# First pipeline of a two-layer kernel: next batch's norm before this batch's splits, larger stores, five Q slots, value bias in PSUM

**Profile.** How to read it: one execution, slowest core, us unless ns; L and a number is a source line. 1 busy time by engine, 2 the same in 40 slices (tenths; PEclk the granted TensorE clock), 3 DMA queues, 4 the chain that set the end, 5 groups by cost and what they waited for, 6 DMA issues and landing times. The chain is left out here.

```text
span 4723.9 us, 93743 instructions
## 1 busy us (share of the span) xinstructions
PE 4224.1 (89%) x31657; PEld 1769.3 (37%) x31657; DVE 3951.2 (84%) x4470; ACT 3687.0 (78%) x4730; POOL 740.5 (16%) x735
## 2 busy tenths in 40 slices
PE   4899999999999999999999998567999999999988
PEld 2233333333333333333333332353555555555455
DVE  5899999999999999999999999635666666666677
ACT  6899999999999999999999999224444444444466
POOL 1100000000000000000000000223454444444410
PEclk7999999999999999999999999587999999999999
DMA  7311111111111111111111110230000000000000
GB/s 225 106 36 39 31 34 39 35 29 39 37 28 39 39 30 35 39 32 33 39 36 29 39 38 15 82 108 4 3 3 3 2 4 3 3 2 3 16 8 12
DMA packets 82163, 162.65 MB, mean 34 GB/s; under 512 B 18116, under 2 KB 39584, under 8 KB 75332
## 3 DMA queue, kind: packets, MB, share of 16 engines
q1 hardware_dynamic: 79956, 156.38, 14.2%
q0 software_dynamic: 2048, 4.21, 0.3%
HBM read 124.77 MB, written 39.96 MB: 35 GB/s over the span
## 5 line engine op out<-in xcount | busy, mean ns | idle before, releaser
L680 ACT ACTIVATE wave<-ps_steps 128x1024 f32<-128x1024 f32 x2560 | 2489.2, 1461 | 0.9 <-PE ps_steps L636 0.9
L718 DVE SCALAR_TENSOR_TENSOR acc<-wave,acur,acc 128x2048 f32<-128x2048 f32 x1024 | 2410.1, 2354 | 49.5 <-ACT wave L680 13.4
L636 PE MATMUL ps_steps<-mrow,kneg 52*128 52x512 bf16 x5120 | 993.4, 385 | 50.9 <-ACT wave L680 50.9
L636 PE MATMUL ps_steps<-mrow,kst 52*128 52x512 bf16 x5120 | 972.6, 377 | 0.0
L636 PE MATMUL ps_steps<-qst,kneg 52*128 52x512 bf16 x5120 | 972.5, 377 | 0.0
L636 PE MATMUL ps_steps<-qst,kst 52*128 52x512 bf16 x5120 | 972.0, 376 | 0.0
L1555 ACT ACTIVATE pr<-ps_s,nb 128x640 f32<-128x640 f32 (+7 forms) x512 | 375.2, 737 | 547.6 <-DVE nb L1603 546.4
L1579 POOL TENSOR_TENSOR pr<-pr,ri 128x640 f32<-128x640 f32 (+7 forms) x512 | 577.7, 1146 | 664.0 <-DVE ri L1608 663.2
L1603 DVE TENSOR_REDUCE nb<-ps_s 128x1 f32<-128x640 f32 (+7 forms) x512 | 364.2, 753 | 372.8 <-PE ps_s L1438 372.8
L636 PEld LDWEIGHTS ps_steps<-mrow,kneg 52*128 52x128 bf16 x5120 | 245.2, 93 | 1042.4 <-ACT wave L680 1024.5
L668 ACT ACTIVATE wt<-acc 128x2048 f32<-128x2048 f32 x257 | 605.0, 2354 | 3.3 <-DVE acc L718 3.3
(11 more groups left out here) (260 smaller groups left out, 2926.5 us busy)
## 6 DMA issues: line engine op xcount, KB each, us to landing
qst<-qs SPq DMA_DIRECT2D x128, 240.0 KB
qst<-qs SPq DMA_DIRECT2D x128, 160.0 KB
qs<-qp SPq DMA_DIRECT2D x60, 256.0 KB, 3.8
qst<-qs SPq DMA_DIRECT2D x128, 80.0 KB
w<-in_w SPq DMA_DIRECT2D x32, 256.0 KB, 3.1
ks<-kp SPq DMA_DIRECT2D x24, 256.0 KB, 3.6
kst<-ks SPq DMA_DIRECT2D x128, 48.0 KB
kneg<-ks SPq DMA_DIRECT2D x128, 48.0 KB
```

The costliest lines, as they stand in the source:

```text
L636: last = nc.tensor.matmul(ps[:, slot[m], a, :], k, q, start=start, stop=stop, skip_group_check=True)
L680: nc.scalar.activation(wave[:, f, qh, :, :], ps[:, slot[m], :, :], ACT.Sin, scale=TURN).then_inc(sines, 1)
L718: nc.vector.scalar_tensor_tensor(out=total, in0=wave[:, f], scalar=acur[:, w, f:f + 1], in1=total, op0=ALU.mult, op1=ALU.add).then_inc(sum ...
```

**Old kernel.**

| what | value |
|---|---|
| median of 3 executions | 4719.23 us (4718.80 to 4728.09) |
| profiled execution: its time / span | 4725.88 us / 4723.9 us |
| mean granted clock of TensorE | 0.963 |
| PE busy | 4224.1 us (89%) |
| VectorE busy | 3951.2 us (84%) |
| ScalarE busy | 3687.0 us (78%) |
| GpSimd busy | 740.5 us (16%) |
| DMA, bytes and mean rate | 162.65 MB, 34 GB/s |
| stores `qs<-qp` | 60 of 256 KB |
| stores `ks<-kp` | 24 of 256 KB |

**Reference program.**

```python
mod = (_silu(L0_c) @ L0_wmod).reshape(4, 6, 1, -1)        # sa, ca, ga, sb, cb, gb
h = _layernorm(x) * (1 + ca) + sa
q, k, v = h @ Wq.T + bq, h @ Wk.T + bk, h @ Wv.T + bv     # 16 heads of 8
sim = (q @ k.T) / sqrt(8) / (abs(temperature) + 0.1)
scores = sum(alpha[f] * sin(2 * pi * sim / freq[f] + phi[f]) for f in range(5))
w = sigmoid(scores); w = w / (w.sum(-1) + 1e-10)
x = x + ga * layernorm(w @ v @ Wo.T + bo) * gamma + beta  # shortened
```

**Change tried.** In `stage_pre`, ScalarE computes the next batch's norm and modulation ahead of the later splits of this batch, and VectorE the statistics for it one batch earlier. Q has five slots, K two. `QS` and `KS` are laid out so that one DMA stores all parts of a frequency or a K. The phase rows are written for one batch (and head 0 once more) instead of four. One sixth of the broadcast `bc` is loaded in `stage_pre`, the rest at the start of `stage_scores0`. The value bias goes into PSUM as a product with ones, and ScalarE writes V into `v9` itself, where GpSimd added the bias before. The clearing of `pv` moves into the end of `stage_pre`. The diff, cut to its core:

```diff
-    NQ, NRES = 4, 3
+    NQ, NRES = NF, 3
             def put_k(b):
                 sp.wait_ge(kneg_d, b + 1)
-                for part in range(6):
-                    sp.dma_start(g.KS[H0 * b:H0 * (b + 1), part], kp[:, part, :]).then_inc(k_out, 16)
+                sp.dma_start(g.KS[H0 * b:H0 * (b + 1)].rearrange("h d r n -> (h d) r n"), kp[:, b % 2]).then_inc(k_out, 16)
             def put_q(m):
                 sp.wait_ge(lo_d, m + 1)
-                for part in range(3):
-                    sp.dma_start(g.QS[H0 * b:H0 * (b + 1), part, :, f, :], qp[:, m % NQ, part, :]).then_inc(q_out[m % NQ], 16)
+                sp.dma_start(g.QS[H0 * b:H0 * (b + 1), :, :, f, :].rearrange("h d r n -> (h d) r n"), qp[:, m % NQ]).then_inc(
+                    q_out[m % NQ], 16)
...
-            for b in range(B):
-                sp.dma_start(g.PH[H0 * b:H0 * (b + 1)].rearrange("h f r n -> (h f) r n"), phr[:]).then_inc(ph_out, 16)
+            sp.dma_start(g.PH[0:H0].rearrange("h f r n -> (h f) r n"), phr[:]).then_inc(ph_out, 16)
+            sp.dma_start(g.PH[H0], phr[0:NF]).then_inc(ph_out, 16)
...
                 put_q(NF * b)
+                put_q(NF * b + 1)
                 put_k(b)
...
-                    sp.dma_start(g.bc[:].rearrange("p j b d -> p (j b d)"), g.BCD.to_broadcast([P, 6 * B * D])).then_inc(bc_in, 16)
+                    sp.dma_start(g.bc[:, 1].rearrange("p b d -> p (b d)"), g.BCD[:, B * D:2 * B * D].to_broadcast([P, B * D])).then_inc(bc_in, 16)
... (TensorE)
+                for k in range(2):
+                    nc.tensor.matmul(psv[:, k, :], g.ones[0:1, :], bv[:].rearrange("p t d -> p (t d)"), start=True, stop=False,
+                                     skip_group_check=True)
                 for t in range(TB):
                     last = nc.tensor.matmul(psv[:, t // 4, P * (t % 4):P * (t % 4 + 1)], hT[:, P * t:P * (t + 1)], w[:, 2, :],
-                                            start=True, stop=True)
+                                            start=False, stop=True, skip_group_check=True)
... (ScalarE)
             modulate(0)
+            sqrt(1)
             for b in range(B):
                 m = NF * b
                 k_part(b, 0, k_mm, b + 1, khi)
                 hi(m)
                 hi(m + 1)
                 k_part(b, 1, ksub, 2 * b + 1, kmid)
                 mid(m)
+                if b + 1 < B:
+                    norm(b + 1)
                 hi(m + 2)
                 k_part(b, 2, ksub, 2 * b + 2, klo)
                 mid(m + 1)
                 copy_v(b)
                 if b + 1 < B:
-                    sqrt(b + 1)
+                    modulate(b + 1)
+                if b + 2 < B:
+                    sqrt(b + 2)
                 hi(m + 3)
                 mid(m + 2)
-                if b + 1 < B:
-                    norm(b + 1)
                 hi(m + 4)
                 mid(m + 3)
-                if b + 1 < B:
-                    modulate(b + 1)
                 mid(m + 4)
... (GpSimd)
-            for b in range(B):
-                pool.wait_ge(v_copied, b + 1)
-                nc.gpsimd.tensor_tensor(g.v9[:, H0 * b:H0 * (b + 1), :, 0:HD0].rearrange("p h t d -> p t h d"),
-                                        vtok[:].rearrange("p t (h d) -> p t h d", h=H0), bias, ALU.add).then_inc(v_stacked, 1)
... (stage_scores0, SyncE)
+            sp.dma_start(g.bc[:, 2:6].rearrange("p j b d -> p (j b d)"),
+                         g.BCD[:, 2 * B * D:].to_broadcast([P, 4 * B * D])).then_inc(tables_in, 16)
+            sp.dma_start(g.bc[:, 0].rearrange("p b d -> p (b d)"), g.BCD[:, 0:B * D].to_broadcast([P, B * D])).then_inc(tables_in, 16)
... (stage_scores0, TensorE; the same products now end stage_pre)
-            for r in range(0, P, 32):
-                last = nc.tensor.matmul(pv[r:r + 32, :], vcur[:, BODY - 1, 0, :], g.bc[:, 0], start=True, stop=True,
-                                        skip_group_check=True)
-            last.then_inc(pv_cleared, 1)
... (build)
-        g.KS = dram("ks", [NBH, 6, HD0, L], BF16)
-        g.QS = dram("qs", [NBH, 3, HD0, NF, L], BF16)
-        g.PH = dram("phd", [NBH, NF, 4, L], BF16)
+        g.KS = dram("ks", [NBH, HD0, 6, L], BF16)
+        g.QS = dram("qs", [NBH, HD0, 3, NF, L], BF16)
+        g.PH = dram("phd", [H0 + 1, NF, 4, L], BF16)
```

More of the change, by code:

```diff
@@ L68, in two, with load_head @@
     return sems(nc, g, name + "_even", name + "_odd")
-def load_head(sp, g, w, n):
+def load_head(sp, g, w, n, h):
     for top in (0, P // 2):
@@ L75, in load_head @@
             sp.dma_start(g.qst[top + lo:top + lo + k * HD0, w, :, :],
-                         g.QS[n, 0:k].rearrange("k d f n -> (k d) f n")).then_inc(g.stack_in[w], 16)
+                         g.QS[n, :, 0:k].rearrange("d k f n -> k d (f n)")).then_inc(g.stack_in[w], 16)
         sp.dma_start(g.qst[top + KROWS:top + SROWS, w, :, :],
-                     g.PH[n].rearrange("f r n -> r f n")).then_inc(g.stack_in[w], 16)
+                     g.PH[h].rearrange("f r n -> r f n")).then_inc(g.stack_in[w], 16)
         for lo, k, part in ((0, 3, 0), (3 * HD0, 2, 1), (5 * HD0, 1, 2)):
             sp.dma_start(g.kst[top + lo:top + lo + k * HD0, w, :],
-                         g.KS[n, part:part + 1].to_broadcast([k, HD0, L])).then_inc(g.stack_in[w], 16)
+                         g.KS[n, :, part].rearrange("(o d) n -> o d n", o=1).to_broadcast([k, HD0, L])).then_inc(g.stack_in[w], 16)
             sp.dma_start(g.kneg[top + lo:top + lo + k * HD0, w, :],
-                         g.KS[n, part + 3:part + 4].to_broadcast([k, HD0, L])).then_inc(g.stack_in[w], 16)
+                         g.KS[n, :, part + 3].rearrange("(o d) n -> o d n", o=1).to_broadcast([k, HD0, L])).then_inc(g.stack_in[w], 16)
 def stage_pre(nc, g):
-    NQ, NRES = 4, 3
+    NQ, NRES = NF, 3
     with ExitStack() as ctx:
@@ L112, in stage_pre @@
                 "cols_done", "cols_turned", "rows_moved", "rows_out", "bc_in", "stats", "aggr", "veps", "root", "rinv", "shifted",
[L113 to L114 removed]
+                "normed", "turned", "moved", "q_mm", "k_mm", "v_mm", "q_copied", "v_copied", "khi", "ksub", "kmid",
+                "klo", "kneg", "hi_d", "res_d", "mid_d", "lo_d", "ph_out", "sum_mm", "rows_set", "ones_set", "pv_cleared")])
         x_in = sems(nc, g, *["p_x_in%d" % b for b in range(B)])
@@ L140, in _ @@
             load_x(1)
-            sp.dma_start(bv[:], g.src["bv0"].to_broadcast([P, D])).then_inc(late_in, 16)
+            sp.dma_start(bv[:], g.src["bv0"].rearrange("p (o d) -> p o d", o=1).to_broadcast([1, 4, D])).then_inc(w_in, 16)
             sp.wait_ge(rows_set, 2)
             sp.wait_ge(phases, 10)
-            for b in range(B):
-                sp.dma_start(g.PH[H0 * b:H0 * (b + 1)].rearrange("h f r n -> (h f) r n"), phr[:]).then_inc(ph_out, 16)
-                if b < 2:
-                    load_x(b + 2)
+            load_x(2)
+            sp.dma_start(g.PH[0:H0].rearrange("h f r n -> (h f) r n"), phr[:]).then_inc(ph_out, 16)
+            sp.dma_start(g.PH[H0], phr[0:NF]).then_inc(ph_out, 16)
+            load_x(3)
             sp.dma_start(g.alpha[:], g.src["alpha_d"].to_broadcast([P, NBH * NF])).then_inc(late_in, 16)
@@ L161, in put_q @@
                 sp.wait_ge(lo_d, m + 1)
-                for part in range(3):
-                    sp.dma_start(g.QS[H0 * b:H0 * (b + 1), part, :, f, :], qp[:, m % NQ, part, :]).then_inc(q_out[m % NQ], 16)
+                sp.dma_start(g.QS[H0 * b:H0 * (b + 1), :, :, f, :].rearrange("h d r n -> (h d) r n"), qp[:, m % NQ]).then_inc(
+                    q_out[m % NQ], 16)
             for b in range(B):
                 put_q(NF * b)
+                put_q(NF * b + 1)
                 put_k(b)
-                for f in range(1, NF):
+                for f in range(2, NF):
                     put_q(NF * b + f)
@@ L174, in _ @@
                     sp.wait_ge(rows_out, 16)
-                    sp.dma_start(g.bc[:].rearrange("p j b d -> p (j b d)"), g.BCD.to_broadcast([P, 6 * B * D])).then_inc(bc_in, 16)
-                    sp.wait_ge(ph_out, 16 * B)
-                    sp.wait_ge(k_out, 96)
+                    sp.dma_start(g.bc[:, 1].rearrange("p b d -> p (b d)"), g.BCD[:, B * D:2 * B * D].to_broadcast([P, B * D])).then_inc(bc_in, 16)
+                    sp.wait_ge(ph_out, 32)
+                    sp.wait_ge(k_out, 16)
                     for k in range(NQ):
-                        sp.wait_ge(q_out[k], 48 * len(range(k, NF, NQ)))
+                        sp.wait_ge(q_out[k], 16 * len(range(k, NF, NQ)))
                     sp.wait_ge(g.stacks_set, 2)
-                    load_head(sp, g, 0, 0)
+                    load_head(sp, g, 0, 0, 0)
             sp.wait_ge(bc_in, 16)
-            sp.wait_ge(late_in, 16 * 4)
+            sp.wait_ge(late_in, 16 * NLATE)
         @block.tensor
@@ L221, in project, with less @@
                     pe.wait_ge(mod_d, 3)
+                for k in range(2):
```

(113 more changed lines are left out.)

10 lines of the change are left out of this document (3 added, 7 removed).

**After the run.** The kernel needs nearly the same time, 0.45% less.

| what | before | changed |
|---|---|---|
| median, of 11 executions each | 4726.16 us | 4705.03 us |
| lowest to highest | 4718.80 to 4734.76 | 4698.00 to 4714.05 |
| changed / before, 95% interval | | 0.9955 (0.9947 to 0.9964) |
| profiled execution, span | 4723.9 us | 4712.2 us |
| first K part of batch 3 starts | 107.00 us | 85.27 us |

The kernel is 21 us faster (17 to 25 by the interval), where 27.5 us was forecast. In the profiled pair the gain is already there at the head loop's first sine (18.6 us) and still there behind the loop (17.5 us). What comes later is the same work, and there the profiled pair gives some of it back: its spans differ by 11.7 us.

A forecast was written before the change was run, and what follows sets the result against it. ScalarE bounds the head loop, which keeps its work; the gain comes before it. Batches 21 to 22 us, tail 4 to 5, loop's start 1 to 2: 4719.2 - 27.5, about 4691.5 us, range 4682 to 4703.

The forecast's parts named there:

- The time of a batch: Before the head loop: roughly 21 us a batch instead of 26 to 31, saving 21 to 22 us over three batches.
- 13 splits and copies: ScalarE's work in a batch: 13 of about 1 us each, plus 3.2 for the norm and 1.5 for the moves.
- The bias products: PE, ahead of the second K part's product: four passes at about 0.9 us, of which 1 to 2 us may show.
- 1 us of waiting: ScalarE in each batch: about 1 us of its wait for PE was still to be left.
- the fifth slot: Q slots before the head loop: it removes ScalarE's 4.84 us wait, counted within the 21 to 22 us of the batches.
- The tail: Stage's end: three larger stores replace nine of twelve, three go ahead of the K store, GpSimd's adds leave; 4 to 5 us.
- The head loop's start: Start of the head loop: it loses the clearing products and waits on less, saving 1 to 2 us.
- The DMA as the limit: Batch stores of 5.5 MB take 16.7 us at 330 GB/s, leaving little air, so more than 33 us gain is unlikely.
- The fear that head 1's load would stall the loop: Head loop: larger stores, delayed broadcast and table copies hold up that load; about 4730 us, called unlikely (slower by over 0.2%: 0.02).

**Why the prediction was right in its direction and wrong in size and range.**

**The main cause.** The new order brings the last batch forward by 21.7 us (its first K part starts at 85.27 us instead of 107.00). But 13.0 us of waits for Q slots in that batch let only 18.6 us reach the head loop (first sine at 118.35 instead of 136.92), and the kernel gains 21 us by the medians. The waits come from the load of head 0's stacks, which SyncE issues for 12.9 us in front of batch 2's stores, and whose Q rows have 3 or 2 as outermost dimension in the new layout. With the load behind the last store there was no such wait at all. In the traces, the new order and the rest of the change have about equal parts in the 18.6 us: with the old order put back and all else as changed, the first sine came at 127.29 us, 9.6 us earlier than before, and the new order adds 8.9. The kernel's times do not separate the two (4712.72 us with the old order, ratio to before 0.9965 with an interval of 0.9951 to 0.9979).

The 18.6 us add up from the two traces: 21.7 from the batches, 1.9 from shorter splits in the last batch, 6.9 from the tail and 1.0 from the loop's start, less 13.0 of new waits.

**The time of a batch: right, by terms that offset each other.** It was put at about 21 us instead of 26 to 31, because the norm and both moves of the next batch come ahead of five splits, which then run while PE projects. Measured: 20.5 to 20.6 us. With ScalarE's and VectorE's old order put back, all else as changed, it was 27.3. The 21 to 22 us forecast over three batches were 21.7. The terms fit less well. 13 splits and copies were counted, and there are 14 (three K parts, ten Q parts, V). The bias products were counted as four passes at 0.9 us, of which 1 to 2 us may show; they took 1.98 us together, and from batch 1 on ScalarE's splits wait for PE at no point, where 1 us of waiting was to be left beside them. In its place ScalarE waits 1.54 us for VectorE's copy of Q and 0.72 us for a remainder between two first K parts, which no term had.

**The Q slots in the last batch: the step that failed.** The prediction said that the fifth slot removes the 4.84 us wait for a slot, and it put waits for slots at nothing. It removed the wait only at the old pace: with the old order and five slots there was none. In the changed kernel the waits are 13.0 us, 9.6 of them for the same store as before, batch 2's first. Slots hide a store's time to land, and that time had not been looked at again: this store took 14.7 us from issue to landing, and was issued 8.7 us after its part was ready (81.31 for 72.6), because the load stood first in SyncE's order. ScalarE now asks for the slot at 86.36 us, 6.9 us earlier than at 93.24 before, and so runs into the same load in the same place. Four runs split the 13.0 us. Loading the Q rows part by part (8 rows a DMA) left 8.3 us. Issuing the load from GpSimd left 4.3, both together 5.2. Issuing it last left none.

**The layout: not seen.** The prediction read the new layout as larger stores only. Used alone in the kernel before, it raised the slot wait from 4.84 to 11.20 us, put the first sine at 142.26 us instead of 136.92, and made the kernel slower by 0.12% (0.02% to 0.22%). The loads' outermost dimension had become 3 or 2.

**The tail: a right mechanism, sized too small.** Fewer stores at the end and no GpSimd adds were put at 4 to 5 us. ScalarE's wait for the barrier behind its last split shrank from 9.64 to 2.71 us, so by 6.9. Seen from batch 3's first K part the stretch to the first sine still grew, from 29.9 to 33.1 us, as the slot waits fall into it; with the old order, where no slot is waited for, it was 21.2.

**The head loop's start: 1 to 2 us forecast, about nothing found.** From the last stage's barrier to the first sine it is 2.6 us instead of 3.65 (115.73 to 118.35, 133.27 to 136.92). The first six sines then take 6.66 us instead of 5.44. PE's granted clock is still at 0.5, which is 1.2 GHz, for its first ten pairs of products there, which take up to 0.63 us a pair instead of 0.38; in the kernel before, only the first three pairs behind the clearing products are slow. That the missing clearing products are the reason was not tested.

**The DMA as the limit.** The prediction used the 16.7 us that a batch's stores take at 330 GB/s only as a reason why more than 33 us was unlikely. The gain stayed below that, but the transfers should have been a term of the sum. The stores alone did fit: with the load out of the way there was no wait, and they took 7.9 us at most to land. The stores and the load together did not.

**The range.** 4682 to 4703 us rested on three executions of the kernel before with a median of 4719.23 us; eleven gave 4726.16. The gain forecast was 27.5 us, the measured one 21, and the time of 4705.03 lies 2 us above the range. Of the 13.5 us between 4691.5 (4719.2 less 27.5 is 4691.7) and 4705.03, 6.9 are this shift of the starting time and 6.4 the smaller gain. That the gain missed by so little is partly luck: 13.0 us of waits were overlooked, and the tail and the last batch's splits gave 4 us more than was counted. The fear that head 1's load would stall the loop did not come true: the loop took 2816.9 us instead of 2815.8.

What stays open: what makes the last 4 to 5 us of the wait. Bytes are one candidate, though 2.7 and 3.4 us of them fall where the DMA engines are only 56% and 65% busy. The small K loads are another, which have 3 or 2 as their outermost dimension before and after the change. This was not tried. Nor was GpSimd's own queue told apart from the order of issues, and no run put the clearing products back at the loop's start.

**What to carry to other kernels.**

When a stage is made faster, go again through every transfer that was free in it: here a load in the middle of the stage, which cost no wait at 27.3 us a batch, took back 12 of 21 us at 20.6. For each buffer slot, compare the time until its reuse with the time from the part's readiness to the landing of its store, queue included, and not with the store's own length. When a DRAM layout is changed for the sake of the stores, read the access patterns of its loads too: here 8 rows outermost instead of 3 or 2 took 4.7 us off a wait.

**What the runs showed of the hardware.**

- DMAs with 3 or 2 as the outermost dimension hold up large ones behind them. In the changed kernel 81 to 88 us moved 167 GB/s at a DMA share of 0.43, with two stores of 768 KB issued at 81.3 and 82.0. With 8 rows outermost the same stretch moved 348 GB/s at 0.93. From 74 to 81 us, while SyncE issues only the load, the share is 0.23 and 0.48. The Trainium skill ("DMA: Bandwidth & Descriptors", "Why a DMA increments its semaphore by 16 and not by 1") says that the slowest dimension of both sides sets how many engines take part. The measured shares agree with that, but no row here counts the engines of one DMA.
- The same page of the Trainium skill, section "Issuing engines are not separate DMA queues", says that starting DMAs from several engines saves only the initiation on the sequencer, usually small beside the DMA. Here that part was not small: SyncE issued for 12.9 us, with the load on GpSimd the store went out at 72.8 instead of 81.3 us, and the wait fell from 13.0 to 4.3 us.
- SyncE can stand in one issue while the DMA engines are more than half idle: 6.00 us from 81.96 us in the changed kernel (DMA share 0.43 from 81 to 88 us), for the 0.53 us that such an issue takes at 102.13.
- A store of the K parts in one DMA of 1536 KB took SyncE 0.35 us at 58.86 us and 1.57 us at 88.00, behind the load. Six stores of 256 KB took 3.77 us at 61.35 us in the kernel before.
- Without the eight clearing products (1.94 us) at the head loop's start, PE's granted clock stood at 0.5 from 116.3 to 120.0 us, for about ten pairs of products; with them it was 0.5 from 133 to 136 us and 1.0 from 137. The first sine came 1.0 us earlier behind the barrier, and the six sines from there took 1.2 us longer.
